# Keeping a sum in SBUF through the last three stages, and rearranging the choice, the pooling and the output of a mixture of specialists

**Trace summary.** The page is one execution under the profiler, slowest core; times in us unless marked ns, Lnnn a source line. Parts: engine busy times, 40 slices in busy tenths (PEclk is TensorE's granted clock), DMA queues, the critical chain, the costliest instruction groups (busy, mean ns, idle before and its releaser), DMA issues. The chain is left out here.

```text
span 7224.3 us, 96722 instructions
## 1 busy us (share of the span) xinstructions
PE 5188.5 (72%) x22750; PEld 3160.2 (44%) x22750; DVE 5418.1 (75%) x10550; ACT 4493.3 (62%) x11841; POOL 4825.0 (67%) x4571
## 2 busy tenths in 40 slices
PE   7767666666766667666666766776889957757758
PEld 7444444444444444344443443333544425635644
DVE  6777777777777777777777777773879989989961
ACT  4666666666666666666666666775346759959920
POOL 3777777777777777777777777771049946927900
PEclk9999999999999999999999998888999978978978
DMA  7887787878878788787887878885100011222335
GB/s 224 285 251 239 248 250 237 252 238 248 250 236 251 239 248 250 236 251 239 248 250 237 251 237 248 302 272 169 33 21 33 33 43 66 103 102 77 104 135 189
DMA packets 588994, 1413.05 MB, mean 196 GB/s; under 512 B 94548, under 2 KB 258657, under 8 KB 584033
## 3 DMA queue, kind: packets, MB, share of 16 engines
q0 software_dynamic: 308224, 1006.95, 45.4%
q1 hardware_dynamic: 278114, 397.66, 16.2%
q10 hardware_dynamic: 2304, 4.20, 0.2%
HBM read 1322.52 MB, written 85.86 MB: 195 GB/s over the span
## 5 line engine op out<-in xcount | busy, mean ns | idle before, releaser
L627 POOL DMA_INDIRECT st_corners<-corner_table,df_rows x3840 | 3638.4, 947 | 1263.2 <-issue 1048.0
L1000 ACT ACTIVATE st_corners<-st_corners,df_share 128x128 f32<-128x128 f32 x3840 | 1225.9, 390 | 1580.6 <-DMA st_corners<-corner_table,df_rows 1546.3
L900 PE MATMUL df_acc_ps<-df_turned,df_tapw 128*128 128x512 f32 x3840 | 1987.4, 643 | 39.7 <-DMA df_tapw<-in_tap_w_dram 36.4
L889 PE MATMUL df_turn_ps<-main_ident,df_sampled 128*128 128x128 f32 x3840 | 649.7, 295 | 1435.7 <-DVE df_sampled L673 1370.2
L889 PEld LDWEIGHTS df_turn_ps<-main_ident,df_sampled 128*128 128x128 f32 x3840 | 447.9, 149 | 2212.2 <-issue 2102.4
L668 DVE TENSOR_TENSOR st_corners<-st_corners,df_part_ps 128x512 f32<-128x512 f32 x960 | 660.3, 688 | 849.5 <-ACT df_part_ps L1000 837.7
L1000 ACT ACTIVATE df_part_ps<-st_corners,df_share 128x128 f32<-128x128 f32 x3840 | 1178.6, 351 | 30.6 <-DVE df_sampled L673 29.8
L173 PE MATMUL st_conv_ps<-st_ow,st_patch 128*128 128x147 f32 (+1 forms) x6272 | 989.8, 304 | 0.0
L900 PEld LDWEIGHTS df_acc_ps<-df_turned,df_tapw 128*128 128x128 f32 x3840 | 731.1, 208 | 571.8 <-issue 529.2
L173 PEld LDWEIGHTS st_conv_ps<-st_ow,st_patch 128*128 128x128 f32 x6272 | 892.8, 200 | 8.8 <-issue 8.1
L657 DVE TENSOR_TENSOR st_corners<-st_corners,df_weight_ps 128x512 f32<-128x512 f32 x960 | 657.9, 685 | 278.2 <-DMA st_corners<-corner_table,df_rows 272.9
(11 more groups left out here) (370 smaller groups left out, 5672.4 us busy)
## 6 DMA issues: line engine op xcount, KB each, us to landing
df_tapw<-in_tap_w_dram SPq DMA_DIRECT2D x962, 128.0 KB
sc_c_row<-c SPq DMA_DIRECT2D x128, 512.0 KB, 3.6
st_corners<-corner_table,df_rows POOLq DMA_INDIRECT x3840
y_b<-st_outs SPq DMA_DIRECT2D x128, 256.0 KB, 4.7
l1f_w<-in_w_dram SPq DMA_DIRECT2D x32, 1024.0 KB, 6.8
fu_spare<-y_b SPq DMA_DIRECT2D x64, 256.0 KB, 5.4
f_y_in<-y_b SPq DMA_DIRECT2D x64, 256.0 KB, 6.2
u<-dw_u SPq DMA_DIRECT2D x64, 256.0 KB, 2.1
```

The lines of the kernel that those rows point to most:

```text
L627: nc.gpsimd.indirect_dma_start(corners[slot][:, j].rearrange("p v c -> p (v c)"), None, tables[g // GPB], bass.IndirectOffsetOnAxis(ap=row ...
L889: t = nc.tensor.transpose(turn_ps[pair][:, j * TILE:(j + 1) * TILE], sampled[pair][:, j, :], ident[:])
L900: m = nc.tensor.matmul(acc_ps[:, h, :], tapw[pair][:, h * P:(h + 1) * P], turned_sb[pair][:], start=first, stop=last, skip_group_check=not ...
L1000: nc.scalar.activation(dst, src, ACT.Copy, scale=share[slot][:, j - VT, v:v + 1]).then_inc(weighed_a, 1)
```

**Starting point.**

- timed runs: 7225.46, 7226.98, 7230.36 us; median 7226.98 us
- span of the profiled execution (first to last instruction): 7224.3 us
- instructions in the span: 96722
- busy, share of the span: DVE 75%, PE 72%, POOL 67%, ACT 62%
- read from and written to HBM: 1322.52 MB, 85.86 MB

**Task.**

```python
x = x + conv_block(x)                               # layer 1; the scan, gate and projection end here
t = tokens(x)                                       # (2, 4096, 128)
n = layer_norm(t)
probs = softmax(n @ gate_w.T + gate_b, axis=tokens) # (2, 4096, 64): softmax over the 4096 tokens
topv, topi = top_k(probs, 8) for every (image, specialist)
pooled = sum over the 8 chosen tokens of topv * n   # (2, 64, 128)
h = gelu(pooled @ weight1[e] + bias1[e])            # 64 specialists, hidden 512
o = h @ weight2[e] + bias2[e]                       # (2, 64, 128)
x = x + scatter_add(topi, topv * o)                 # the result
```

**Modification.** Five things change, all in the last stages:

1. `gate_and_project` adds into a tile `x[b]` that lives until the program's end (both images, 2 x 16 KB of each partition), and stores nothing; `x3` is gone. VectorE's own last sum ends the stage.
2. `norm_and_choose` transposes straight from `x[b]`; the ring `x_in` and its 16 loads are gone. SP's queue there now holds the gate weights, then `bias1` (moved here from the next stage), then the specialists' first weights. `bias2` stays in `specialists` and has a semaphore of its own, for which VectorE waits ahead of its first second-layer bias.
3. The choice: `match_replace` writes to `chosen`; the marked places are turned into probabilities in four quarters of 1024 columns on VectorE, and each quarter is scaled by ScalarE, the first ahead of the pooling, the others in the middle of the pooling's preceding quarter. PE waits for a quarter before its first transpose from it.
4. Pooling: the transposed chosen weights [128 tokens x 128 rows] are stationary, and both images' tokens move (256 columns), one matmul a step. Of the result, the two useful quarters are copied to `select` and transposed once by PE.
5. `give_back` adds into the resident `x[b]` in 16 chunks of 512 columns with eight PSUM banks; SP only stores.

Two small tiles (`stats`, `mean`) move to an inner scope so that their room is free later.

The diff, cut to its core:

```diff
@@ gate_and_project
-            for c in range(GPB):
-                sp.wait_ge(summed, c + 1)
-                sp.dma_start(out_dram[b, :, cols(c)], x[:, cols(c)]).then_inc(stored, 16)
-            sp.wait_ge(stored, 16 * GPB)
...
             finish(GPB - 1)
+            dve.wait_ge(summed, GPB)
@@ convolutions
+        x = [sb(f"x{b}", [P, L]) for b in range(B)]
@@ norm_and_choose, sync
-            for k in range(RING):
-                load(k)
             sp.wait_ge(cleared, 1)
...
-            for k in range(RING, GROUPS):
-                sp.wait_ge(tokens, k - RING + 1)
-                load(k)
+            for b in range(B):
+                sp.dma_start(bias1[b * EPG:(b + 1) * EPG], d["b1"].rearrange("(g e) h -> e g h", e=EPG))\
+                    .then_inc(bias_loaded, 16)
             for s in range(WSLOTS):
                 expert_weights(sp, d, w1, w2, w_loaded, s, s)
@@ norm_and_choose, tensor
-            pe.wait_ge(picked, 1)
             for t in range(TPI + 1):
                 if t < TPI:
+                    if t % TPC == 0:
+                        pe.wait_ge(scaled_done, t // TPC + 1)
...
-                    for b in range(B):
-                        m = nc.tensor.matmul(pool_ps[b][:, 0:SPECIALISTS], tok_sb[:, b * TPI + u, :],
-                                             chosen_tok[u % 2][:, b * SPECIALISTS:(b + 1) * SPECIALISTS],
-                                             start=(u == 0), stop=(u == TPI - 1))
-                    m.then_inc(pooled, 1)
+                    nc.tensor.matmul(pool_ps, chosen_tok[u % 2][:], tok_sb[:, u::TPI, :], start=(u == 0),
+                                     stop=(u == TPI - 1)).then_inc(pooled, 1)
+            pe.wait_ge(across, B)
+            nc.tensor.transpose(across_ps, select[:], ident[:]).then_inc(across, 1)
@@ norm_and_choose, scalar
-            nc.scalar.activation(scaled[:], prob[:], ACT.Copy, scale=total[:]).then_inc(scaled_done, 1)
+            def scale(q):
+                act.wait_ge(picked, q + 1)
+                part = chosen[:, q * LC:(q + 1) * LC]
+                nc.scalar.activation(part, part, ACT.Copy, scale=total[:]).then_inc(scaled_done, 1)
+            scale(0)
             for t in range(TPI):
+                if t % TPC == TPC // 2 and t // TPC + 1 < CHOICES:
+                    scale(t // TPC + 1)
@@ norm_and_choose, vector
-            v.scalar_tensor_tensor(out=chosen[:], in0=taken[:], scalar=0.0, in1=scaled[:], op0=ALU.is_lt,
-                                   op1=ALU.mult).then_inc(picked, 1)
+            for q in range(CHOICES):
+                part = slice(q * LC, (q + 1) * LC)
+                v.scalar_tensor_tensor(out=chosen[:, part], in0=chosen[:, part], scalar=0.0, in1=prob[:, part],
+                                       op0=ALU.is_lt, op1=ALU.mult).then_inc(picked, 1)
@@ specialists
-                sp.dma_start(bias1[b * EPG:(b + 1) * EPG], d["b1"].rearrange("(g e) h -> e g h", e=EPG))\
-                    .then_inc(bias_loaded, 16)
...
+                if g == 0:
+                    dve.wait_ge(bias2_loaded, 16 * B)
@@ give_back
+            for n in range(GROUPS):
+                sp.wait_ge(summed, n + 1)
+                sp.dma_start(out_dram[n // GPB, :, cols(n)], x[n // GPB][:, cols(n)]).then_inc(stored, 16)
+            sp.wait_ge(stored, 16 * GROUPS)
...
+                nc.tensor.matmul(ps[n % RING][:], back_sb[n // GPB][:], chosen[:, cols(n)],
+                                 start=True, stop=True).then_inc(product, 1)
...
+                nc.vector.tensor_tensor(part, part, ps[n % RING][:], ALU.add).then_inc(summed, 1)
```

More of the change, by code:

```diff
@@ L2781, in convolutions @@
                     scan(nc, f"sc{b}", d, b, ident, delta_sb, dut_sb, bt_sb, c_dram)
-                gate_and_project(nc, f"gp{b}", d, b, ident, xs_sb, dut_sb, u_dram, gate_dram, x2, x3)
-    sweep(nc)
+                gate_and_project(nc, f"gp{b}", d, b, ident, xs_sb, dut_sb, u_dram, gate_dram, x2, x[b])
+        sweep(nc)
+        layer1_ffn(nc, d, ident, x, out)
 SPECIALISTS = 64
@@ L2797, in expert_weights, with norm_and_choose @@
     sp.dma_start(w2[s][:], d["w2"][:, bass.ds(g * EPG, EPG)]).then_inc(loaded[s], 16)
-def norm_and_choose(nc, d, ident, x_dram, tok_sb, chosen, pooled_sb, w1, w2, w_loaded):
+def norm_and_choose(nc, d, ident, x, tok_sb, chosen, pooled_sb, w1, w2, w_loaded, bias1, bias_loaded):
     eps = 1e-5
-    RING, BANKS, CHANS = 8, 3, 4
+    BANKS, CHANS = 3, 4
+    CHOICES = 4
     TPI = TILES // B
+    TPC = TPI // CHOICES
+    LC = L // CHOICES
     with ExitStack() as ctx:
@@ L2828, in norm_and_choose @@
         turn_ps = [tok_ps[s][:, 0, :] for s in range(2)]
-        pool_ps = chan_ps
+        pool_ps = chan_ps[0][:, 0:B * P]
+        across_ps = chan_ps[1][:, 0:P]
         constant = sem("constant")
         cleared = sem("cleared")
-        x_loaded = [sem(f"x_loaded{r}") for r in range(RING)]
         tokens = sem("tokens")
@@ L2886, in turn @@
                 for j in range(TPG):
-                    last = nc.tensor.transpose(tok_ps[k % BANKS][:, j, :], x_in[k % RING][:, j * TILE:(j + 1) * TILE],
-                                               ident[:])
+                    at = c * SPAN + j * TILE
+                    last = nc.tensor.transpose(tok_ps[k % BANKS][:, j, :], x[b][:, at:at + TILE], ident[:])
                 last.then_inc(tokens, 1)
@@ L3171, in _, with give_back @@
                                      ACT.Gelu).then_inc(active, 1)
-def give_back(nc, chosen, back_sb, x_dram, out_dram):
+def give_back(nc, chosen, back_sb, x, out_dram):
+    RING = 8
     with ExitStack() as ctx:
-        sb, pb, sem = tools(nc, ctx, "gb")
-        x = [sb(f"x{s}", [P, 2 * SPAN]) for s in range(4)]
-        ps = [pb(f"ps{s}", [P, 2, SPAN]) for s in range(4)]
-        loaded = [sem(f"loaded{s}") for s in range(4)]
+        _, pb, sem = tools(nc, ctx, "gb")
+        ps = [pb(f"ps{s}", [P, SPAN]) for s in range(RING)]
         product = sem("product")
@@ L3220, in _ @@
         @block.vector
         def _(dve):
-            for n in range(B * PARTS):
-                dve.wait_ge(loaded[n % 4], 16 * (n // 4 + 1))
+            for n in range(GROUPS):
+                part = x[n // GPB][:, cols(n)]
                 dve.wait_ge(product, n + 1)
-                nc.vector.tensor_tensor(x[n % 4][:], x[n % 4][:], ps[n % 4][:].rearrange("p k n -> p (k n)"),
-                                        ALU.add).then_inc(summed, 1)
-def layer1_ffn(nc, d, ident, x3, out):
+                nc.vector.tensor_tensor(part, part, ps[n % RING][:], ALU.add).then_inc(summed, 1)
@@ L3231, in layer1_ffn @@
+def layer1_ffn(nc, d, ident, x, out):
     with ExitStack() as ctx:
@@ L3238, in layer1_ffn @@
         w_loaded = [sem(f"w_loaded{s}") for s in range(WSLOTS)]
+        bias1 = sb("bias1", [B * EPG, EGROUPS, HIDDEN])
+        bias_loaded = sem("bias_loaded")
         with ExitStack() as c1:
@@ L3241, in layer1_ffn @@
             tok_sb = sb1("tok", [P, TILES, P])
-            norm_and_choose(nc, d, ident, x3, tok_sb, chosen, pooled_sb, w1, w2, w_loaded)
-        specialists(nc, d, ident, pooled_sb, back_sb, w1, w2, w_loaded)
-        give_back(nc, chosen, back_sb, x3, out)
+            norm_and_choose(nc, d, ident, x, tok_sb, chosen, pooled_sb, w1, w2, w_loaded, bias1, bias_loaded)
+        specialists(nc, d, ident, pooled_sb, back_sb, w1, w2, w_loaded, bias1, bias_loaded)
+        give_back(nc, chosen, back_sb, x, out)
 def build(nc, d, out):
-    x2, x3 = [nc.dram_tensor(f"x{n}", [B, P, L], F32, kind="Internal").ap() for n in (2, 3)]
+    x2 = nc.dram_tensor("x2", [B, P, L], F32, kind="Internal").ap()
     RETIRED.clear()
```

81 lines of the change are left out of this document (26 added, 55 removed).

**Forecast.** The last 340 us were read as a chain of differently bound stages: pooling by TensorE at half clock, give_back by a DRAM round trip. Gains 4.0 + 2.9 + 2.1 + 9.0 + 7.4 + 17.7 = 43.1 us gave 7184 us, range 7174 to 7201.

**After the run.** The edit saved 0.52% of the run time.

The changed kernel takes 7191.45 us (median of 4 runs, 7185.97 to 7193.10) beside 7228.67 before: a ratio of 0.9948 (95% interval 0.9934 to 0.9961), 37 us less, where 7184 with a range of 7174 to 7201 was forecast. In a later series it took 7191.23 (5 runs) beside 7230.4, ratio 0.9944 (0.9931 to 0.9958). The profiled execution took 7190.81 us, its span is 7189.0. The median is 7 us above the forecast, at the upper edge of the 7177 to 7191 that was given for the likeliest case alone.

What follows compares the result with a forecast made beforehand.

Steps and rivals of the forecast that it cites:

- the likeliest case: Whole kernel: every part gains as forecast, to 7184 us, own range 7177 to 7191; chance 0.78.
- Seams: End of gate_and_project, twice: issuing the store and waiting for it to land go, 2.0 us an image, 4.0 in all.
- Start of norm_and_choose: Stage opening: with x resident, TensorE starts with the stage instead of after the first loads; 2.9 us gained.
- Choice: Before pooling: only one quarter of selection and scaling stands ahead of TensorE's first transpose; 2.1 us gained.
- Pooling: Pooling stretch: gain only by the clock rising after 4 us, then steps of 0.54 us; net 9.0 us gained.
- the end part: Behind the pooling: two copies, a transpose and a third copy in place of two copies; 0.7 us more.
- Head of specialists: First passes: bias1 loaded a stage ahead ends a wait, and a still high clock shortens the first pass; 7.4 us gained.
- the clock would still be high after 2.8 us without matmuls: First pass of specialists: a clock kept high from the pooling saves 1.6 us of up to 2.15.
- give_back: Last stage: no DRAM round trip, TensorE's 15.80 us unchanged, stores overlapping; 17.7 us gained.
- the 2.0 us of a single store: give_back stores: one store's 2.0 us was read as agreeing with a fixed 2 us on each DMA.
- Slower by the gathers: Gathers: removing x3 moves DRAM tensors; gathers landing 11.2 ns later cost 43 us, 20 ns give 7261 us; chance 0.03.
- a sign against me: Before the last stages: any difference ahead of 6410 us would show the prediction wrong.

Runs made afterwards that it cites:

- the old form: Changed kernel with the earlier pooling matmuls (tokens stationary, two matmuls of 64 columns for each tile): pooling stretch 31.67 us at clock 0.50, against 23.36.
- the stores awaited: Changed kernel, but each of the 16 result stores must land before the next is issued: give_back 35.9 us, against 20.5.
- the second one of the changed kernel: Changed kernel run again without an edit: median 7191.23 us, its trace 7205.20 us, pooling stretch 22.68 us.
- the lead of two: Changed kernel with pooling's transposes two steps ahead of the matmuls, three banks and copies for two: every step at the high clock 0.54 us, stretch 21.05.
- x3 declared: Changed kernel with the unused DRAM tensor x3 still declared: total 7200.58 us, the first image's last sum ending at 6424.05 us.
- the three later series: Changed kernel again, 7191.23 us; with transposes two steps ahead and matmuls nobody reads in the gaps, 7180.14; that plus choice by comparison, 7171.79.

**Why the prediction was right.**

The mechanism held in each part, except that the clock was not kept from the pooling to the first pass in this trace; several sizes were off. The gain of the stages in the two profiled runs is 38.4 us for 43.1 forecast.

- *Seams:* 4.0 forecast, 3.9 measured (1.95 and 1.94).
- *Start of norm_and_choose:* 2.9 forecast and measured. The norm's loop behind it took 0.6 us longer (69.50 to 70.07 us from TensorE's start to the exponential's end); that is within its scatter, which is 69.50 to 70.13 in the two traces of before and 67.56 to 71.85 in the nine others that have the changed kernel's loop as it is.
- *Choice:* 2.1 forecast, 1.96 measured (13.56 to 11.60).
- *Pooling:* 9.0 forecast, 8.24 in the stretch less 0.93 in the end part (0.7 forecast), 7.3 measured. That the gain is in the clock alone was right: the old form stays at 0.50. Three sizes were off. The clock rose after 6.0 us and not 4 (in two other traces of the same pooling, the stores awaited and the second one of the changed kernel, after some 3.4, and the stretch took 22.68 us); a step took 0.585 us and not 0.54, for which I had looked at TensorE's work and not at the round through ScalarE's copy (two steps of lead give 0.54); and the scalings cost 0.9 us and not 2.1, since TensorE has work queued while ScalarE is away. The last two errors cancel by luck: 26 steps of 0.045 us more, 1.2 us, against 1.2 us less of stalls.
- *Head of specialists:* 7.4 forecast, 6.5 measured. That the clock would still be high after 2.8 us without matmuls was the step that failed here: the first pass saved 0.45 us (5.75 to 5.30) and not 1.6. The clock was high in three runs with this head (first pass 3.60 us: the stores awaited, the lead of two, the second trace of the changed kernel, whose head is 8.22) and not in four (5.23 to 5.30). Of the five traces with the changed kernel's pooling as it is, the two with 22.68 us kept the clock and the three with 23.26 to 23.36 did not; why is open.
- *give_back:* 17.7 forecast, 16.4 measured: TensorE needs 16.99 us and not the 15.80 that I took over from before. With the same code it took 15.37 to 16.99 in eight traces; at 13.97 all high, the difference is what a clock that rises earlier or later costs. One reading of the rows was loose: the 2.0 us of a single store hold its issue, its moving and its landing, so that they don't show a fixed part of 2 us.
- *Slower by the gathers:* not at the size of that rival (43 us or more). The unchanged program up to the first image's last sum did end 3.7 us later in the profiled run (3.1 with the scan between the seams), which I had named as a sign against me. With x3 declared it was later still. Over all traces the first image's last sum ended at 6412.3 and 6415.1 us in the two of before, and at 6415.8 to 6433.8 in the eleven of the changed kernel and its variants. In the timed series the gain is 37.2 and 39.2 us, beside 38.4 and 41.0 in the stages of the two traces, so that the medians leave 1 to 2 us for it; the interval of the ratio, 28 to 48 us of gain, bounds it no closer. In the three later series the profiled run was the longest of five (7205.20 beside 7186.97 to 7191.24 for the changed kernel), so that the traces show more of this than the medians do. Why the profiled runs of the changed kernels are late in the gathers, by up to 18 us with the same instructions, stays open.

The Trainium skill ("TensorE: Matmul & The Clock Gate", Part 4: PE-mode transpose) says that a transpose does not count as busy for the clock as a matmul does. Here a loop with one transpose in each step rose to 1.00, and a loop with the same transposes beside 64-column matmuls stayed at 0.50; the old form against the new one shows that the matmuls decided, and leaves open what the transposes count.

**What to carry to other kernels.**

A busy TensorE row is not a fast one: read the granted clock of the stretch, and where it is 0.50 under a full row, try another form of the same work (here the other operand stationary, one matmul for two) and see by the clock whether it helps. Where a stage starts at the low clock behind a gap, work that nobody reads can fill the gap, but count its records and end it before the real work is due. In a loop through several engines, see whether a step is longer than the busiest engine's own work; here (0.585 us for 0.54) a third buffer and one more step of lead took the difference away. And read a gain against a second trace of the same kernel: pooling, head and give_back each differed by 0.7 to 1.7 us between traces of the same code.

**What the runs showed of the hardware.**

- A TensorE that is busy all the time can stay at half clock: with one transpose and four records of 64 columns a step it was busy 31.43 of 31.60, 31.45 of 31.61 and 31.51 of 31.67 us at a granted clock of 0.50 throughout, in three traces.
- The delay until the clock rises is no constant: in give_back, with the same instructions, TensorE was busy 15.37 to 16.99 us in eight traces, where 13.97 is all high; in the pooling the clock rose some 3.4 us after the first transpose in two traces and 6.0 in the first.
- A gap of 3.06 us between pooling and the first pass, with one transpose in it, left the clock high in some runs and not in others; one of 6.3 us, behind the last specialist, let it fall in each run in which nothing filled it.
- 16 stores of 256 KB, each 2.0 us from issue to landing alone, took 20.5 us of stage when overlapped, bound by TensorE, and 35.9 one by one.
